# Three PSUM banks for the first scores of an attention layer, two for its small steps, and new orders of work on TensorE, ScalarE and VectorE

### What is the reference?

```python
def _L0_attn_ref(x, Wq, Wk, Wv, Wo):          # x is the layer norm of the input
    q, k, v = (split_heads(x @ W.T) for W in (Wq, Wk, Wv))
    q_c = q - q.mean(axis=-1, keepdims=True)
    k_c = k - k.mean(axis=-1, keepdims=True)
    cov = jnp.einsum('bhqd,bhkd->bhqk', q_c, k_c) / d
    q_var = (q_c * q_c).sum(axis=-1, keepdims=True) / (d - 1)
    k_var = (k_c * k_c).sum(axis=-1, keepdims=True) / (d - 1)
    var = jnp.einsum('bhqo,bhko->bhqk', q_var, k_var) / d
    attn = jax.nn.softmax(cov + var, axis=-1)
    return merge_heads(jnp.einsum('bhqk,bhkd->bhqd', attn, v)) @ Wo.T

x = x + _L0_attn_ref(_layernorm(x), Wq, Wk, Wv, Wo)
x = x + _L0_ffn_ref(_layernorm(x), ...)       # gate, 2 of 8 experts for each token, shared expert
```

### What was edited?

The first scores get the banks 0, 1 and 7, in turn over the 16 tiles of an iteration; the small steps get 5 and 6 alone. The three loops over u with their lists of small work are replaced by orders written out for TensorE, ScalarE and VectorE. Within a unit the order of first and second scores now varies, and several small steps move. On SyncE and GpSimd the code is regrouped; the one step that changes its place there is GpSimd's copy of the turned rows, which now stands before the layer norm and the scatter, in place of behind them.

```diff
-        ps_s1 = [ps[:, q, :].rearrange("p (a t) -> p a t", a=2) for q in range(QT)]
+        s1_banks = [0, 1, 7] * 5 + [1]
+        ps_s1 = [ps[:, bank, :].rearrange("p (a t) -> p a t", a=2) for bank in s1_banks]
...
-        MISC = dict(OTT0=0, OTT1=0, ONT=0, QK=0, RT=1, V=1, T=1, WO=1, X2T=1, MT1=2, VAR=2, POS=2, MT0=2, CNT=2)
+        MISC = dict(RT=1, MT1=1, MT0=0, V=1, OTT1=0, OTT0=0, VAR=0, T=0, ONT=1, POS=1, QK=0, WO=1, X2T=1, CNT=1)
...
+        def s1_free(n):
+
+            return max((m for m in range(n) if s1_banks[m] == s1_banks[n]),
+                       default=max(m for m in range(len(s1_banks)) if s1_banks[m] == s1_banks[n]) - len(s1_banks)) + 1
...
-                prev = [None] * 3
+                prev = [None] * 2
...
-                                wait(pe, s["max_r"], QT * (UNITS * i + u - 1) + q + 1)
+                    wait(pe, s["max_r"], QT * UNITS * i + s1_free(QT * u + q))
```

The new order of TensorE in an iteration (`first` is one matmul of first scores, `second` the two matmuls of one head's second scores; the conditions and the shared expert's tiles at the end of each unit are left out):

```diff
+                    first(i, par, 0, 0)
+                        rows_in(i - 4, par)
+                    second(i, par, 0, 0)
+                    second(i, par, 0, 1)
+                    first(i, par, 0, 1)
+                    values(i, par, 0)
+                        maxima(i - 1, 1)
...
+                    first(i, par, 1, 0)
+                    second(i, par, 1, 0)
+                    first(i, par, 1, 1)
+                    second(i, par, 1, 1)
+                        gates(i - 4)
...
+                        variances(i + 1)
+                    first(i, par, 2, 0)
+                    first(i, par, 2, 1)
+                    second(i, par, 2, 0)
+                    second(i, par, 2, 1)
+                        values_in(i, par)
+                        heads_out(i - 2, 1)
+                    values(i, par, 2)
...
+                    first(i, par, 3, 0)
+                    second(i, par, 3, 0)
+                    first(i, par, 3, 1)
+                    second(i, par, 3, 1)
...
+                        heads_in(i - 2)
+                        tokens_in(i + 2)
+                    first(i, par, 4, 0)
+                    first(i, par, 4, 1)
+                    second(i, par, 4, 0)
+                    second(i, par, 4, 1)
+                    values(i, par, 4)
+                        maxima(i, 0)
...
+                    first(i, par, 5, 0)
+                    second(i, par, 5, 0)
+                    first(i, par, 5, 1)
+                    second(i, par, 5, 1)
+                        projections(i + 2, par)
...
+                    first(i, par, 6, 0)
+                        ranks(i - 4)
+                    second(i, par, 6, 0)
+                    first(i, par, 6, 1)
+                    second(i, par, 6, 1)
+                    values(i, par, 6)
...
+                    first(i, par, 7, 0)
+                        heads_mixed(i - 2)
+                    second(i, par, 7, 0)
+                    second(i, par, 7, 1)
+                    first(i, par, 7, 1)
+                        heads_out(i - 1, 0)
```

The new order of VectorE in units 0 to 3 and of ScalarE in units 2 and 4, the same way (units 4 to 7 of VectorE hold the ranks' results, `low`, the residual and its statistics):

```diff
+                    row_maximum(i, 0, 0)
+                        normalised(i - 2, 0)
+                    row_maximum(i, 0, 1)
+                        guess(i - 3)
...
+                    row_maximum(i, 1, 0)
+                        logits_read(i - 4)
+                    row_maximum(i, 1, 1)
+                        largest(i - 4)
+                        variances_low(i + 1)
+                        their_experts(i - 4)
...
+                    row_maximum(i, 2, 0)
+                        as_float(i - 4)
+                        one_hot(i - 4)
+                    row_maximum(i, 2, 1)
+                        denominators(i - 2, 1)
+                        normalised(i - 2, 1)
...
+                    row_maximum(i, 3, 0)
+                        both(i - 4)
+                    row_maximum(i, 3, 1)
...
+                        maxima_high(i, 0)
+                        maxima_low(i, 0)
...
+                    exps(i, 2, 0)
+                    exps(i, 2, 1)
+                        values_out(i, par)
+                    values(i, 2)
...
+                        heads_out(i - 2)
+                        tokens_out(i + 2, par)
+                    exps(i, 4, 0)
+                    exps(i, 4, 1)
+                        maxima(i, 0)
+                    values(i, 4)
```

More of the change, by code:

```diff
@@ L348, in iteration @@
                     if has(i, 1):
-                        maxima(i - 1, nxt, 1)
+                        maxima(i - 1, 1 - par, 1)
                     if has(i, -1):
[L351 to L358, removed]
+                        variances_out(i + 1, 1 - par)
+                        load(i + 1, 1 - par, 0)
                     if has(i, 0):
@@ L361, in iteration @@
                     if has(i, -2):
[L362 to L371, removed]
+                        rows_out(i + 2, par)
                 run(sp, iteration, {0: lambda: load_w1(0), 1: lambda: load_w1(1), 2: lambda: (load_w1(2), load_w2(0, 2)), 3: lambda: (load_w1(3), load_w2(2, 4)), 4: lambda: load_w2(4, 6), 5: lambda: load_w2(6, NE), B - 2: load_last_w2})
@@ L498, in maxima @@
                                          mi[f"MT{half}"].bitcast(BF16)[0:2 * HG, 0:2 * S], ACT.Copy).then_inc(s["mt_r"], 1)
-                def iteration(i, par):
[L501 to L557, removed]
@@ new lines, in exps, with values @@
+                def exps(i, u, a):
+                    if not has(i, 1):
+                        return
+                    b, g = i - 1, u // 2
+                    act.wait_ge(s["st_ps"], H * b + 2 * u + a + 1)
+                    if a == 0:
+                        wait(act, s["pv_ps"], G * b + g - 1)
+                    nc.scalar.activation(probs[g % 2][:, 2 * (u % 2) + a, :, :].rearrange("p q t -> p (q t)"), ps_st[a], ACT.Exp).then_inc(s["exp_r"], 1)
+                def values(i, u):
+                    b, g, lag = pv_at(i, u)
+                    if not has(i, lag):
+                        return
+                    act.wait_ge(s["pv_ps"], G * b + g + 1)
+                    wait(act, s["ott_ps"], GP * (b - 1) + g // GP + 1)
+                    nc.scalar.activation(oT[:, g, :], ps_pv[:, 0:S], ACT.Copy).then_inc(s["ot_r"], 1)
@@ new lines, in values_out, with variances_high @@
+                def values_out(b, bp):
+                    act.wait_ge(s["v_ps"], b + 1)
+                    wait(act, s["pv_ps"], G * (b - 1))
+                    if isinstance(b, int) and b == 0:
+                        act.wait_ge(s["vx_init"], 1)
+                    for q in range(QT):
+                        last = nc.scalar.activation(vx[bp][:, q, :, 0:D], mi["V"][:, q * E:(q + 1) * E].rearrange("p (h d) -> p h d", d=D), ACT.Copy)
+                    last.then_inc(s["v_r"], 1)
+                def variances_high(b):
+                    act.wait_ge(s["var_ps"], b + 1)
+                    wait(act, s["vars_out"], VARS_OUT * b)
+                    nc.scalar.activation(var_hi[:, :], mi["VAR"][0:2 * ROWS, 0:S], ACT.Copy).then_inc(s["var_hi_r"], 1)
@@ new lines, in squares, with rows_out @@
+                def squares(b):
+                    wait(act, s["var_ps"], b)
+                    nc.scalar.activation(qk_sq[:, :, :], mi["QK"].rearrange("p (a t) -> p a t", a=2), ACT.Square).then_inc(s["sq_r"], 1)
+                def rows_out(b):
+                    act.wait_ge(s["x2t_ps"], b + 1)
+                    wait(act, s["rt_ps"], b)
+                    wait(act, s["xkeep"], b)
+                    nc.scalar.activation(x2nT[:, :], mi["X2T"][:, 0:S], ACT.Copy).then_inc(s["x2nT_r"], 1)
@@ new lines, in iteration @@
+                def iteration(i, par):
+                    exps(i, 0, 0)
+                    exps(i, 0, 1)
+                    values(i, 0)
+                    for n in shared_here(i, 0):
+                        shared(n)
+                    if has(i, 1):
+                        maxima(i - 1, 1)
+                    exps(i, 1, 0)
+                    exps(i, 1, 1)
+                    if has(i, -1):
+                        variances_high(i + 1)
+                    for n in shared_here(i, 1):
+                        shared(n)
+                    exps(i, 2, 0)
+                    exps(i, 2, 1)
+                    if has(i, 0):
+                        values_out(i, par)
+                    values(i, 2)
+                    for n in shared_here(i, 2):
+                        shared(n)
+                    exps(i, 3, 0)
+                    exps(i, 3, 1)
+                    for n in shared_here(i, 3):
+                        shared(n)
+                    if has(i, 2):
+                        heads_out(i - 2)
+                    if has(i, -2):
+                        tokens_out(i + 2, par)
+                    exps(i, 4, 0)
+                    exps(i, 4, 1)
+                    if has(i, 0):
+                        maxima(i, 0)
+                    values(i, 4)
+                    for n in shared_here(i, 4):
+                        shared(n)
+                    exps(i, 5, 0)
```

(208 more changed lines are left out.)

364 lines of the change are left out of this document (127 added, 237 removed).

### Where does the old version spend its time?

The page is one execution under the profiler, slowest core; times in us unless marked ns, Lnnn a source line. Parts: engine busy times, 40 slices in busy tenths (PEclk is TensorE's granted clock), DMA queues, the critical chain, the costliest instruction groups (busy, mean ns, idle before and its releaser), DMA issues.

```text
span 563.8 us, 14436 instructions
## 1 busy us (share of the span) xinstructions
PE 469.2 (83%) x4140; PEld 351.0 (62%) x4178; DVE 388.8 (69%) x1186; ACT 322.1 (57%) x743; POOL 274.4 (49%) x542
## 2 busy tenths in 40 slices
PE   3679887888888898898889979888699999999900
PEld 2235454555555555565555548887599999999900
DVE  5577776888888888888788853656465556556337
ACT  2227776777777777777777855443244544454524
POOL 4533224674546454655464564352036566666630
PEclk9988999999999999999999999998799999999965
DMA  7323443243122312231232000002312322232147
GB/s 219 98 59 101 134 118 82 76 125 90 50 59 72 88 44 60 73 84 46 56 107 62 22 21 10 11 21 77 94 30 75 83 68 75 75 81 74 37 162 284
DMA packets 61409, 45.13 MB, mean 80 GB/s; under 512 B 9011, under 2 KB 56923, under 8 KB 61356
## 3 DMA queue, kind: packets, MB, share of 16 engines
q1 hardware_dynamic: 56812, 36.06, 23.0%
q0 software_dynamic: 4544, 8.44, 4.9%
HBM read 25.24 MB, written 19.87 MB: 80 GB/s over the span
## 4 chain that ended last, share of the span: by engine, by line
PE 53%; DVE 22%; issue 10%; DMA 5%; SPq 5%; ACT 4%; DVEq 1%; POOL 0%; POOLq 0%; another core or an unknown queue 0%; ACTq 0%
PE ps L1112 16%; DVE negmax L967 9%; PE ps L722 6%; PE ps L626 6%; PE ps L733 5%; PE ps L1101 4%; PE ps L1102 4%; PE ps L1103 4%; DMA ka<-dk 2%; ACT probs L547 2%; PE ps L1091 2%; DMA xrows<-pad_row 1%; PE ps L676 1%; PE ps L677 1%; DVE ve L835 1%
## 5 line engine op out<-in xcount | busy, mean ns | idle before, releaser
L967 DVE TENSOR_REDUCE negmax<-ps 128x2 f32<-128x512 f32 x256 | 171.4, 682 | 43.1 <-PE ps L722 32.9
L547 ACT ACTIVATE probs<-ps 128x512 f32<-128x512 f32 x256 | 138.9, 595 | 65.7 <-PE ps L733 62.7
L722 PE MATMUL ps<-ka,qa 128*128 128x512 bf16 x218 | 77.0, 397 | 32.7 <-DVE negmax L967 23.3
L446 POOL DMA_INDIRECT xrows<-xrow,slot x64 | 63.7, 995 | 75.3 <-issue 75.3
L733 PE MATMUL ps<-qa,ka 128*128 128x256 bf16 x512 | 78.2, 274 | 1.2 <-ACT probs L547 0.9
L626 PE MATMUL ps<-probs,vx 128*32 128x256 f32 x1024 | 68.5, 385 | 0.2 <-ACT probs L547 0.2
L733 PEld LDWEIGHTS ps<-qa,ka 128*128 128x128 bf16 x512 | 49.0, 98 | 27.7 <-ACT probs L547 3.0
L1332 POOL DMA_INDIRECT orows<-vx,probs x40 | 41.7, 1042 | 47.8 <-DVE vx L1270 37.8
L722 PEld LDWEIGHTS ps<-ka,qa 128*128 128x128 bf16 x256 | 21.9, 98 | 60.6 <-DVE negmax L967 44.4
L1332 POOL DMA_INDIRECT orows<-vx,ka x38 | 40.2, 1057 | 21.4 <-DVE vx L1270 14.0
L626 PEld LDWEIGHTS ps<-probs,vx 128*32 128x32 f32 x1024 | 26.7, 109 | 22.1 <-issue 10.5
(11 more groups left out here) (206 smaller groups left out, 1141.0 us busy)
## 6 DMA issues: line engine op xcount, KB each, us to landing
qa<-dq SPq DMA_DIRECT2D x32, 128.0 KB
ka<-dk SPq DMA_DIRECT2D x128, 32.0 KB
probs<-xrows SPq DMA_DIRECT2D x20, 129.0 KB, 2.2
ka<-xrows SPq DMA_DIRECT2D x19, 129.0 KB, 2.3
dq<-qk_parts SPq DMA_DIRECT2D x16, 128.0 KB
dk<-qk_parts SPq DMA_DIRECT2D x16, 128.0 KB
w1f<-L_ffn_W SPq DMA_DIRECT2D x8, 256.0 KB, 3.2
records<-L_ffn_W SPq DMA_DIRECT2D x8, 256.0 KB, 3.7
```

The costliest lines, as they stand in the source:

```text
L446: nc.gpsimd.indirect_dma_start(out=xrows, out_offset=bass.IndirectOffsetOnAxis(ap=slot[par][:, n:n + 1], axis=0), in_=xrow[par][:, q, k, : ...
L547: nc.scalar.activation(probs[g % 2][:, 2 * (u % 2) + a, :, :].rearrange("p q t -> p (q t)"), ps_st[a], ACT.Exp).then_inc(s["exp_r"], 1)
L722: nc.tensor.matmul(ps_s1[q][:, :, :], qa[par][:, g, q * P:(q + 1) * P], ka[par][:, g, j:j + 2, :], start=True, stop=True).then_inc(s["s1_p ...
L967: nc.vector.tensor_reduce(negmax[:, q, 2 * u:2 * u + 2], ps_s1[q], AX.X, ALU.max, negate=True).then_inc(s["max_r"], 1)
```

### What were the times without the change?

| | |
|---|---|
| median of 3 runs | 565.14 us (564.85 to 567.26) |
| profiled execution, own time | 565.61 us |
| its span | 563.8 us |
| TensorE matmul busy | 469.2 us (83%) |
| VectorE busy | 388.8 us (69%) |
| ScalarE busy | 322.1 us (57%) |
| GpSimd busy | 274.4 us (49%) |
| row maxima, L967, 256 of them | 171.4 us busy, 682 ns each; 43.1 us idle before them |
| first scores, L722 | 77.0 us busy; 32.7 us idle before them |
| exponentials, L547, 256 of them | 138.9 us busy, 595 ns each; 65.7 us idle before them |

### What happened to the run time?

Change in run time: -4.4%.

The kernel became faster: 540.92 us median of 4 runs (538.57 to 542.34) against 565.1 us before; the ratio is 0.956 with a 95% interval of 0.9519 to 0.9601. The forecast of 556 us (546 to 568) had the sign right and the size far too small. The profiled execution after took 538.57 us and has a span of 536.7 us. It is the fastest of the four, so the spans of the two traces differ by 27.1 us where the medians differ by 24.2.

A forecast was written before the change was run, and what follows sets the result against it. TensorE's 16.6 us an iteration were taken as the floor. Savings of 1.9 less new costs of 1.0 gave 0.9 us, perhaps cut to 0.6; times 16, 10 to 14 us, less 1 or 2: 556 us, range 546 to 568.

The forecast's parts named there:

- What bounds the kernel: Attention iterations: TensorE's 16.6 us are the floor; about 2.2 us an iteration goes to waits that the change touches.
- The third bank removes about 1.2 of 1.45 us of waiting for row maxima: Attention iterations: a third first-score bank lets TensorE run one tile further ahead, saving about 1.2 of 1.45 us each.
- The ranks no longer stand behind the variances, 0.7 us: Attention iterations: the ranks now stand far behind the variances, so TensorE's wait of 0.7 us goes.
- A new wait of 0.8 us in unit 2: Unit 2: turning of the heads shares bank 1 with the values' projection and waits about 0.8 us for ScalarE's copy.
- VectorE's read of the gates costs 0.2 us: Attention iterations: VectorE's read of the gates, between two row maxima, may cost 0.2 us.
- VectorE's 15.83 us and the links between its small operations cut the gain by a third: Attention iterations: VectorE's 15.83 us and its linked small operations may cut the gain from 0.9 to 0.6 us each.
- Less 1 or 2 us for the last sequences: Last sequences: routing steps now stand further apart, which takes 1 or 2 us off the total gain.
- The strongest way to the other side: VectorE idles through unit 2's steps and the gates; each iteration 0.4 us longer, 572 us; chance of slower 0.16.

### Why was the prediction wrong in size and right in sign?

The main cause of the 24.2 us: TensorE has the most work in an attention iteration and sets its length, and the change took away nearly all that it waited. From 120 to 290 us it waited 19.3 us before (12.3 for VectorE's row maxima to free a bank of first scores, 6.4 with the ranks for the low variances in the same bank, 0.6 for which the profile names no cause) and 1.3 us after; an iteration went from 18.87 to 16.58 us, of which its matmuls fill 16.46. It took both halves of the change: three banks in the old orders gave 562.7 us, the new orders with the old banks 554.3, both together 540.9. With the change as it stands except for the third first-score bank the kernel took 558.2.

**What bounds the kernel: right.** The forecast took TensorE's 16.6 us as the floor and the waits on row maxima and on the low variances, 2.2 us an iteration, as all that there was to gain. The iteration came down to 16.58. That is 2.29 us over the nine steady iterations; over all 16 iterations the attention stage gained 28.7 us in the trace, 1.8 each, so multiplying by 16 was roughly right for a sum without the step that failed, and would be too much for the steady saving.

**The third bank removes about 1.2 of 1.45 us of waiting for row maxima: right for the two halves together.** Over nine iterations the wait went from 1.37 to 0.13 us. It holds only in the new order. With three banks and the old order it stayed at 0.68, and with the new orders and two banks at 1.26, so the saving was not the bank's own.

**The ranks no longer stand behind the variances, 0.7 us: right.** That wait is gone in the trace. The ranks also stand in another bank now (POS=1, VAR=0).

**A new wait of 0.8 us in unit 2, because the values' projection and the turning of the heads (TensorE's transposes of their outputs) share bank 1: false, and this is the step that failed.** The table of banks in the diff reads V=1, OTT1=0: the two stand in different banks. The trace after shows both of them, the copy that was thought to lie between, and VectorE's low variances, the reader that the turning does wait for in its own bank 0:

```profile
197.71 0.40 DVE L1069 TENSOR_TENSOR var_lo<-ps,var_hi 64x256 bf16<-64x256 f32 x1
...
197.88 0.61 PE L762 MATMUL ps<-wvT,xnT 128*128 128x128 f32 x4
...
198.33 0.60 PE L721 MATMUL ps<-cst,oT 128*128 128x128 f32 x4
...
198.83 0.46 ACT L535 ACTIVATE vx<-ps 128x128 f32<-128x128 f32 x2
```

The turning starts at 198.33 us, half a microsecond before ScalarE begins the copy. The low variances end at 198.11, 0.2 us ahead of it (0.2 to 0.4 us in each of the nine iterations), so the new order meets this bank only just in time.

The mechanism was sound for a kernel that has the conflict: with the turning moved into the values' bank and nothing else changed, TensorE waited 0.9 us an iteration for that copy and the kernel took 554.5 us, 13.6 more, which is where the forecast lay. The charge of 0.8 us times 16 is 13 us of the 15 by which the forecast missed. That the total of 13.6 meets it so closely is partly luck: each of the nine steady iterations got 1.36 us longer, and the first ones hardly at all. Without the charge the forecast's own sum is 1.7 us an iteration, which gives about 539 us, or 548 with its last cut by a third; 540.9 was measured.

**VectorE's read of the gates costs 0.2 us: not seen.** VectorE does wait for TensorE's small steps (for the ranks 5.7 us from 120 to 290 us), but over the same stretch its list has no wait for the gates, and TensorE's list has none that follows from either.

**VectorE's 15.83 us and the links between its small operations cut the gain by a third: wrong.** VectorE's busy time is itself 15.0 us an iteration after (14.97 and 15.00 in two windows), and TensorE was busy for 32.92 of 33.13 us in them. VectorE had 1.5 us to spare. The forecast took the 15.83 us as fixed, but VectorE's busy time itself fell by 0.8 us an iteration, with some small steps getting shorter for a reason that is not shown.

**Less 1 or 2 us for the last sequences: about right.** From the last product with the values to the first up-projection of a routed tile it takes 69.9 us in place of 68.2. The trace shows a place where that can come from, though no run took it away. The turned rows of a sequence are now made at the start of the next iteration, which in the last iterations lies behind tiles of the shared expert, and GpSimd, whose copy of them moved ahead of its scatter, stands still:

```profile
330.65 0.40 POOL L444 COPY w1f<-x2nT 128x256 f32<-128x256 f32 x1 [12.55 <-ACT x2nT L572]
```

TensorE later waits 3.2 us for the token rows that GpSimd makes behind this. Before, GpSimd's wait for these turned rows at this stage was 5.9 us.

**The strongest way to the other side, 572 us by VectorE idling through unit 2 and the gates: not met.** Its condition fails with the shared bank, and even with the turning put into the values' bank the kernel took 554.5 us and was faster than before. The kernel was near another loss, one that the forecast did not name. With the variances' matmuls alone put back behind the values' products of unit 2, it took 567.0 us, no faster than before: TensorE waited 0.72 us an iteration for VectorE's normalising, which reads the same bank, and 1.01 for the low variances. So the gain hung on where one step of two matmuls stood.

### What carries over to other kernels?

When the engine that sets the pace is blocked only by others that must free its buffers, take the length of one period less that engine's own work: this is the bound on any change of buffers or order that leaves the work as it is. Here it was 2.4 us of 18.9 (the listed waits named 2.1 of it), and the change reached 2.3. Fewer buffers for small steps cost little if, in the written order, each step's reader is done before the next step comes to that buffer, and can cost all of the gain if one is not (0.9 and 1.7 us an iteration in the two kernels with such a step); write the sequence of steps for each bank from the table before pricing it, and check each neighbour. Buffers and orders are to be tried together: apart, these two looked like 4 and 12 us, together they were 24.

### What did the runs show that was not expected?

The two halves do more together than the sum: 3.8 and 12.2 us alone, 24.2 together. The excess holds against the noise: taken at the ends of their intervals, the two ratios alone give at most 3.4% together, and both changes in one gave at least 4.0%. With waits of several kinds in one loop, a halved wait (12.3 to 6.2 us for row maxima with the third bank alone) shortened the iteration by only 0.2 us, because TensorE stood at small steps in its place: with two banks for them in place of three, it waited 1.22 us an iteration there, against 0.71 before.
